# Attention setup folded into the recurrence's setup, and attention over raw context rows in the last stage

## The chip, the cores and the metric

One core of one Trainium2 chip. The metric is the device time of one launch in microseconds (us), median of several runs.

## The reference, cut to what matters

A decoder layer: an sLSTM stack (4 layers, 4 heads, a scan over 1024 positions), then cross-attention over 6404 context rows of 96 values with 16 heads of 64, then a top-1 mixture of 8 experts.

```python
# sLSTM, for each layer l in 0..3
x = x + _slstm_layer(_ln(x, ln1_w[l]), ...)       # 256 x 4 sequential steps of h, c, n, m
x = x + _ffn(_ln(x, ln2_w[l]), ff_up[l], ff_down[l])
# cross-attention
q = (x @ Wq).reshape(B, Nq, h, dh)                # h = 16, dh = 64
k = (context @ Wk).reshape(B, Nk, h, dh)          # Nk = 6404, context has 96 columns
v = (context @ Wv).reshape(B, Nk, h, dh)
scores = jnp.einsum('bqhd,bkhd->bhqk', q, k) * scale
attn = jax.nn.softmax(scores, axis=-1)
out = jnp.einsum('bhqk,bkhd->bqhd', attn, v).reshape(B, Nq, h * dh)
return out @ Wo + bo
```

## The kernel before

The recurrence runs as 38 chunks of 32 steps; in each step TensorE, ScalarE and VectorE pass a small state around, and other work is slotted in at given steps. A first block (`attention_prepare`) loads the attention weights and the context, forms for each head Wq·Wk (`qk_w`) and Wv·Wo (`vo_w`), and turns the context to keys; a second block, the recurrence's setup, follows behind a barrier. In the first 10 chunks keys and values are projected per head (`ByHead`, 104 pieces of keys, 102 of values) and stored to DRAM as fp16 high and low parts. In the other 28 chunks the attention of the first 512 query rows runs beside the recurrence, on the context itself (`vals`, 97 columns wide) with `qk_w` and `vo_w`. The last 512 rows are done behind the recurrence by `attention_tail`, head by head: 16 heads of 51 key tiles, scores from the projected keys, exponentials split in a high part (`ph`) and a low part (`pl`), and for each tile four matmuls of `ph` with the head's values `vc` (64 high columns, a one, 64 low columns) and four of `pl` with its first 65 columns. The experts come last.

Of the kernel before, what the change touches and what calls it, by code (L numbers as in the profile page):

```python
# [14 lines left out]
P = 128  # L15
Q = 32
# [22 lines left out]
class Attention:  # L39
# [9 lines left out]
    def __init__(self, nc, ctx, ctx_inside, dims, blocks_inside):  # L49
# [19 lines left out]
        self.wo_t = sb("wo_t", [DHEAD, HEADS, D])  # L69
# [12 lines left out]
        self.wv_h = sb_inside("wv_h", [DC, HEADS * DHEAD], F16)  # L82
        self.wv_l = sb_inside("wv_l", [DC, HEADS * DHEAD], F16)
        self.vo_w = sb_inside("vo_w", [DC, HEADS, D])
        self.vals = sb_inside("vals", [P, KT, DC + 1])
        self.qk_w = sb_inside("qk_w", [P, HEADS, DC])
# [17 lines left out]


def attention_prepare(nc, at, ctx_in, w):

    D, HEADS, DHEAD, NK, DC, KT, N = at.D, at.HEADS, at.DHEAD, at.NK, at.DC, at.KT, at.N
    full = (KT - 1) * P
    with ExitStack() as ctx:  # L110
        def sb(name, shape, dt=F32):
            return ctx.enter_context(nc.sbuf_tensor(name, shape, dt))

        def ps(name, shape, dt=F32):
            return ctx.enter_context(nc.psum_tensor(name, shape, dt))

        sems = []

        def sem(name):
            s = ctx.enter_context(nc.semaphore(name))  # L120
            sems.append(s)
            return s

        ctx_f = sb("ctx_f", [P, KT, DC])
        wq_sb = sb("wq_sb", [P, HEADS * DHEAD])
        wk_sb = sb("wk_sb", [DC, HEADS * DHEAD])
        wv_sb = sb("wv_sb", [DC, HEADS * DHEAD])
        wo_sb = sb("wo_sb", [DHEAD, HEADS, D])
        wt = sb("wt", [DHEAD, 2, 3, P])
        KP = [ps(f"KP{i}", [P, 512]) for i in range(3)]  # L130
        WT = [ps(f"WT{i}", [P, 512]) for i in range(2)]
        WP = [ps(f"WP{i}", [P, 512]) for i in range(2)]
        d_ctx, d_wt, d_post = sem("d_ctx"), sem("d_wt"), sem("d_post")
        c_zero, c_ident, c_one, w_t, w_tc, w_p, w_pc, k_t, k_hi, k_tc, c_pick, w_hi = (
            sem(n) for n in ("c_zero", "c_ident", "c_one", "w_t", "w_tc", "w_p", "w_pc", "k_t", "k_hi", "k_tc", "c_pick", "w_hi"))
        with nc.Block() as block:
            @block.sync
            def _(sp):
                for dst, src in ((wq_sb[:, :], w["Wq"]), (wk_sb[:, :], w["Wk"]), (wv_sb[:, :], w["Wv"]),
                                 (wo_sb[:, :, :], w["Wo"].rearrange("(h i) n -> i h n", i=DHEAD))):  # L140
                    sp.dma_start(dst, src).then_inc(d_wt, 16)
                sp.wait_ge(c_zero, 1)
                sp.dma_start(ctx_f[:, 0:KT - 1, :], ctx_in[0:full, :].rearrange("(j p) d -> p j d", p=P)).then_inc(d_ctx, 16)
                sp.dma_start(ctx_f[0:at.LAST, KT - 1, :], ctx_in[full:NK, :]).then_inc(d_ctx, 16)
                sp.dma_start(at.post_w[:, :], w["post_w"].unsqueeze(0).broadcast_to([P, D])).then_inc(d_post, 16)
                sp.wait_ge(d_post, 16)

            @block.gpsimd
            def _(pool):
                pool.memset(ctx_f[:, KT - 1, :], 0.0).then_inc(c_zero, 1)  # L150
                pool.memset(at.identa[:, :], 0.0).then_inc(c_one, 1)
                pool.wait_ge(c_one, 1)
                pool.affine_select(out=at.identa[:, :], in_=at.identa[:, :], compare_op=ALU.not_equal, fill=1.0,
                                   base=0, pattern=[[-1, P]], channel_multiplier=1).then_inc(c_ident, 1)
                pool.memset(at.vals[:, :, DC:DC + 1], 1.0)
                pool.memset(at.ln_prob[:, :], at.LN_PROB)
                pool.memset(at.neg_half[:, :], -0.5)
                pool.memset(at.o_sb[:, :], 1.0)
                pool.memset(at.qh[:, :, :], 0.0)
                pool.memset(at.ql[:, :, :], 0.0)  # L160

            @block.scalar
            def _(a):
                s = nc.scalar
                a.wait_ge(d_wt, 16 * 4)
                for i in range(2):
                    s.activation(at.wq_d[:, :, i * DHEAD:(i + 1) * DHEAD], wq_sb[:, :].rearrange("p (h d) -> p h d", h=HEADS),
                                 ACT.Copy, scale=at.QK_SCALE * float(DHEAD) ** -0.5)
                s.activation(at.wk_h[:, :], wk_sb[:, :], ACT.Copy)
                s.activation(at.wv_h[:, :], wv_sb[:, :], ACT.Copy).then_inc(w_hi, 1)  # L170
                s.activation(at.wo_t[:, :, :], wo_sb[:, :, :], ACT.Copy, scale=1.0 / at.C_SCALE)
                a.wait_ge(d_ctx, 32)
                s.activation(at.vals[:, :, 0:DC], ctx_f[:, :, :], ACT.Copy, scale=at.C_SCALE)
                for j in range(0, KT, 4):
                    n = min(4, KT - j)
                    a.wait_ge(k_t, j // 4 + 1)
                    s.activation(at.keys_h[0:DC, j * P:(j + n) * P], KP[(j // 4) % 3][0:DC, 0:n * P], ACT.Copy,
                                 scale=at.C_SCALE).then_inc(k_hi, 1)

            @block.tensor  # L180
            def _(pe):
                pe.wait_ge(c_ident, 1)
                pe.wait_ge(d_wt, 16 * 4)

                def turn(h):
                    cols = slice(h * DHEAD, (h + 1) * DHEAD)
                    if h >= 2:
                        pe.wait_ge(w_tc, h - 1)
                    b = WT[h % 2]
                    pe.transpose(b[0:DHEAD, 0:P], wq_sb[:, cols], at.identa[:, :])  # L190
                    pe.transpose(b[0:DHEAD, P:P + DC], wk_sb[:, cols], at.identa[0:DC, 0:DC])
                    pe.transpose(b[0:DHEAD, 2 * P:2 * P + DC], wv_sb[:, cols], at.identa[0:DC, 0:DC]).then_inc(w_t, 1)

                turn(0)
                for h in range(HEADS):
                    if h + 1 < HEADS:
                        turn(h + 1)
                    pe.wait_ge(w_tc, h + 1)
                    if h >= 2:
                        pe.wait_ge(w_pc, h - 1)  # L200
                    b = WP[h % 2]
                    pe.matmul(b[:, 0:DC], wt[:, h % 2, 0, :], wt[:, h % 2, 1, 0:DC], start=True, stop=True)
                    pe.matmul(b[0:DC, P:2 * P], wt[:, h % 2, 2, 0:DC], wo_sb[:, h, :], start=True, stop=True).then_inc(w_p, 1)
                pe.wait_ge(d_ctx, 32)
                for j in range(0, KT, 4):
                    b = KP[(j // 4) % 3]
                    if j >= 12:
                        pe.wait_ge(k_tc, j // 4 - 2)
                    for i in range(j, min(j + 4, KT)):
                        mm = pe.transpose(b[0:DC, (i - j) * P:(i - j + 1) * P], ctx_f[:, i, :], at.identa[:, :])  # L210
                    mm.then_inc(k_t, 1)

            @block.vector
            def _(dve):
                v = nc.vector
                v.memset(at.pick_den[:, :], 0.0).then_inc(c_pick, 1)
                dve.wait_ge(c_pick, 1)
                v.memset(at.pick_den[DC:DC + 1, :], 1.0)
                for h in range(HEADS):
                    dve.wait_ge(w_t, h + 1)  # L220
                    if h >= 2:
                        dve.wait_ge(w_p, h - 1)
                    v.tensor_copy(wt[:, h % 2, 0, :], WT[h % 2][0:DHEAD, 0:P])
                    v.tensor_copy(wt[:, h % 2, 1:3, 0:DC],
                                  WT[h % 2][0:DHEAD, P:3 * P].rearrange("p (a c) -> p a c", a=2)[:, :, 0:DC]).then_inc(w_tc, 1)
                    dve.wait_ge(w_p, h + 1)
                    v.tensor_scalar(at.qk_w[:, h, :], WP[h % 2][:, 0:DC], at.QK_SCALE * float(DHEAD) ** -0.5, None, ALU.mult)
                    v.tensor_scalar(at.vo_w[:, h, :], WP[h % 2][0:DC, P:2 * P], 1.0 / at.C_SCALE, None, ALU.mult).then_inc(w_pc, 1)
                v.memset(at.keys_h[DC:DC + 1, :], at.M_ONE)
                dve.wait_ge(d_wt, 16 * 4)  # L230
                dve.wait_ge(w_hi, 1)
                v.tensor_tensor(at.wk_l[:, :], wk_sb[:, :], at.wk_h[:, :], ALU.subtract)
# [2269 lines left out]
```

## Time and profile before

| what | value |
| --- | --- |
| median of 3 runs | 4542.35 us (4532.09 to 4545.08) |
| profiled execution, its own time and span | 4545.85 us, span 4544.1 us |
| PE, DVE, ACT, POOL busy over the span | 85%, 80%, 62%, 23% |
| stretch 3600 to 4000 us (in the tail): PE, DVE, ACT, POOL busy | 355.71, 328.16, 305.63, 325.68 us |
| granted PE clock: 0 to 60 us, 180 to 1000 us, 3600 to 4000 us | 1.00, 0.50, 0.99 |

The granted clock is a share of the full 2.4 GHz. The first state update of the recurrence is at 124.0 us; 364 of them lie between there and 1040.0 us, 2.52 us apart on average. The first load of the tail is issued at 3317.63 us.

### The profile page before, as it was taken

The page shows a single profiled execution, that of the slowest core. Times are in us where ns is not written, and L with a number is a line of the kernel's source. Part 1 is how long each engine was busy: PE and PEld are TensorE (multiplying, and loading weights), DVE is VectorE, ACT ScalarE, POOL GpSimd, SP SyncE. Part 2 cuts the span into 40 slices and gives each one's busy share as a digit, 9 for nine tenths or more (in the row PEclk, how much of TensorE's full clock was granted, in tenths as well). Part 3 has the DMA queues.
Part 4 walks back from the last instruction along what each step waited for, and adds up shares of the span by engine and source line. Part 5 has one row for each costly group of instructions (what it writes and reads, how often), then busy time and mean ns, then how long its engine had stood idle before and what let it go on. Part 6 is the DMA issues. An engine that isn't in the chain of part 4 may idle for free. (4 is left out here: it accounts for less than half of the span.)

```text
span 4544.1 us, 104550 instructions
## 1 busy us (share of the span) xinstructions
PE 3847.7 (85%) x37946; PEld 2067.0 (45%) x37946; DVE 3629.3 (80%) x15783; ACT 2821.0 (62%) x9013; POOL 1054.5 (23%) x1218
## 2 busy tenths in 40 slices
PE   3777777746999999999999999999958988889987
PEld 2334333333454454454454454454414555555545
DVE  4777888878888788888888888888668888878865
ACT  2555555543666666666666666666717777777774
POOL 1000000000000000000000000000028888788883
PEclk7555555555999999999999999999959999999998
DMA  2122122200000000000000000000041221222200
GB/s 64 65 71 66 65 75 70 77 6 3 3 4 3 3 4 2 4 4 2 3 2 2 4 2 2 3 2 2 3 116 38 75 75 47 66 75 58 55 23 24
DMA packets 92506, 144.25 MB, mean 32 GB/s; under 512 B 11956, under 2 KB 85492, under 8 KB 86836
## 3 DMA queue, kind: packets, MB, share of 16 engines
q1 hardware_dynamic: 91988, 137.57, 10.8%
q8 instruction: 298, 4.88, 0.5%
q14 instruction: 220, 1.80, 0.1%
HBM read 80.56 MB, written 55.77 MB: 30 GB/s over the span
## 5 line engine op out<-in xcount | busy, mean ns | idle before, releaser
L1270 PEld LDWEIGHTS G<-st,rec_w 128*128 128x128 f16 x19456 | 608.8, 100 | 895.5 <-DVE st L1430 856.5
L1694 POOL TENSOR_TENSOR plt<-pft,pht 128x512 f16<-128x512 f32 x765 | 876.5, 1171 | 241.6 <-DVE pht L1932 164.6
L1270 PE MATMUL G<-st,rec_w 128*128 128x1 f16 x19456 | 683.8, 165 | 287.5 <-DVE st L1430 268.4
L1222 PE MATMUL OA<-pf,vals 128*97 128x512 f32 (+1 forms) x1632 | 852.5, 603 | 0.7
L1166 ACT ACTIVATE st<-hb 32x16 f16<-32x16 f32 x1216 | 258.9, 213 | 704.4 <-DVE hb L1425 703.8
L267 DVE TENSOR_REDUCE mx<-MT 128x1 f32<-128x512 f32 (+1 forms) x832 | 521.1, 661 | 93.6 <-PE MT L1747 89.8
L1689 ACT ACTIVATE pft<-ST,ln_prob 128x512 f32<-128x512 f32 (+1 forms) x816 | 540.9, 687 | 68.0 <-PE ST L1769 67.7
L1146 ACT ACTIVATE pf<-SC,ln_prob 128x512 f32<-128x512 f32 (+1 forms) x816 | 560.7, 687 | 20.5
L267 DVE TENSOR_REDUCE mx<-MB 128x1 f32<-128x512 f32 (+1 forms) x832 | 537.6, 660 | 43.5 <-PE MB L259 29.0
L1687 ACT ACTIVATE pht<-ST,ln_prob 128x512 f16<-128x512 f32 x510 | 350.9, 688 | 262.0 <-PE ST L1769 256.5
L1157 ACT ACTIVATE tf<-G 32x16 f32<-32x16 f32 x1216 | 213.0, 175 | 356.9 <-PE G L1270 328.6
L1401 DVE SCALAR_TENSOR_TENSOR uu<-tf,cn 32x32 f32<-32x32 f32 x1216 | 213.8, 176 | 257.0 <-ACT tf L1157 246.5
L792 POOL TENSOR_SCALAR vare<-yvar 128x4 f32<-128x4 f32 x39 | 7.6, 194 | 1557.8 <-DVE yvar L904 1557.8
L1747 PE MATMUL MT<-kc,qd 128*128 128x512 f16 (+1 forms) x832 | 303.7, 392 | 59.8 <-DVE mx L267 59.7
L1817 PE MATMUL OT<-vc,pht 128*128 128x129 f16 (+1 forms) x3264 | 324.9, 223 | 20.2 <-DVE o_n L1888 19.1
L800 POOL TENSOR_SCALAR vare<-mv 128x1 f32<-128x1 f32 x78 | 15.0, 192 | 1399.9 <-DVE mv L810 1399.9
L1222 PEld LDWEIGHTS OA<-pf,vals 128*97 128x97 f32 (+1 forms) x1632 | 270.5, 167 | 149.7 <-issue 12.9
L1826 PEld LDWEIGHTS OT<-vc,plt 128*128 128x128 f16 (+1 forms) x3264 | 181.9, 98 | 324.7 <-POOL plt L1694 244.8
L259 PE MATMUL MB<-keys_h,qh 96*128 96x512 f16 (+1 forms) x832 | 302.1, 388 | 28.7 <-DVE mx L267 23.6
L1407 DVE RECIPROCAL rn<-cn 32x16 f32<-32x16 f32 x1216 | 293.0, 241 | 41.8
L1932 DVE CAST pht<-pft 128x512 f16<-128x512 f32 (+1 forms) x306 | 250.6, 819 | 85.5 <-ACT pft L1689 84.5
L252 PE MATMUL SC<-qh,keys_h 97*128 97x512 f16 (+1 forms) x816 | 316.4, 388 | 0.0
(365 smaller groups left out, 7259.8 us busy)
## 6 DMA issues: line engine op xcount, KB each, us to landing
vc<-scr_v SPq DMA_DIRECT2D x16, 1644.8 KB, 15.8
kc<-scr_k SPq DMA_DIRECT2D x32, 816.0 KB, 12.7
scr_v<-v_hl SPq DMA_DIRECT2D x24, 1032.0 KB, 5.6
scr_k<-k_hl SPq DMA_DIRECT2D x192, 128.0 KB, 1.7
k<-scr_k SPq DMA_DIRECT2D x16, 816.0 KB, 6.7
w<-in_L_ffn_W SPq DMA_DIRECT2D x16, 256.0 KB, 4.7
xin<-x SPq DMA_DIRECT2D x38, 48.0 KB, 1.8
scr_v<-v_hl SPq DMA_DIRECT2D x2, 774.0 KB, 5.2
```

The lines of the kernel that those rows point to most:

```text
L252: return pe.matmul(bank[0:k, :], at.keys_h[:, keys], at.qh[:, unit, :], start=False, stop=True)
L259: return pe.matmul(bank[:, 0:a1 - a0], at.qh[0:at.DC, unit, i * P:(i + 1) * P], at.keys_h[0:at.DC, a0:a1], start=True, stop=True)
L267: return at.nc.vector.tensor_reduce(at.mx[:, i, c:c + 1], bank[:, 0:a1 - a0], AX_X, ALU.max)
L1146: s.activation(pf[0:rows, tile % 2, :], SC[tile % 2][0:rows, :], ACT.Exp, scale=1.0 / at.S_SCALE, bias=at.ln_prob[0:rows, 0:1]).then_inc(p ...
L1222: pe.matmul(OA[0:at.DC + 1, :], at.vals[0:rows, i, :], pf[0:rows, tile % 2, :], start=(i == 0), stop=(i == KT - 1)).then_inc(pv_done, 1)
L1270: mm = pe.matmul(g[:, t, c:c + 1], rec_w[:, c, :], st[:, c:c + 1], start=False, stop=(c == C - 1), skip_group_check=True)
L1407: v.reciprocal(rn[:, :], cn[:, 1, :]).then_inc(o_and_r, 1)
L1687: s.activation(ph[0:k, t % NP_, :], SC[t % NS][0:k, :], ACT.Exp, scale=1.0 / at.S_SCALE, bias=at.ln_prob[0:k, 0:1])
L1689: s.activation(pf[0:k, t % NP_, :], SC[t % NS][0:k, :], ACT.Exp, scale=1.0 / at.S_SCALE, bias=at.ln_prob[0:k, 0:1]).then_inc(p_done, 1)
L1694: return eng.tensor_tensor(pl[0:k, t % NP_, :], pf[0:k, t % NP_, :], ph[0:k, t % NP_, :], ALU.subtract)
L1747: pe.matmul(MB[done % 2][:, 0:a1 - a0], qd[:, h % NK_, i * P:(i + 1) * P], kc[:, h % NK_, a0:a1], start=True, stop=True).then_inc(m_done, 1)
L1817: pe.matmul(OA[i // 2][:, (i % 2) * 256:(i % 2) * 256 + VC], ph[0:k, t % NP_, i * P:(i + 1) * P], vc[0:k, g % 2, j, :], start=(j == 0 and ...
```

## The change

`attention_prepare` is gone. Its loads (now issued by ScalarE's queue), the key transposes and the constants are in the setup block of the recurrence, whose loads are in another order and whose transposes have two banks instead of one. The products `qk_w` and `vo_w` are formed one head at a time in chunk steps of the first 10 chunks (48 steps: turn, qk, vo), as are the scaled query weights. Values are no longer projected per head nor stored. The context is split once, in 9 chunk steps, into high and low parts in `vals_c` (96 high columns, a one, 96 low columns), which stays in SBUF; the tail multiplies all heads' probabilities with it and projects with `vo_w` (96 rows) instead of `wo_t` (64 rows).

```diff
-        self.wo_t = sb("wo_t", [DHEAD, HEADS, D])
+        self.vals_c = sb("vals_c", [P, KT, 2 * DC + 1], F16)
+        self.vo_w = sb("vo_w", [DC, HEADS, D])
...
-def attention_prepare(nc, at, ctx_in, w):
...
-class ByHead:
-    PLACES = (0, 1, 2, 3, 4, 5, 7, 8, 11, 12, 13, 14, 15, 18, 19, 20, 21, 25, 28, 30, 31)
...
+class WeightsByHead:
+    PLACES = (3, 5, 6, 9, 23)
+    T_SPLIT, SPLIT_TILES, T_QUERY = 29, 6, 27
...
+class KeysByHead:
+    PLACES = (0, 2, 4, 7, 8, 11, 12, 15, 18, 19, 21)
...
@@ setup of the recurrence: scalar, tensor and vector queues
-                    a.wait_ge(d_w, 16 * (12 + L))
+                    full = (KT - 1) * P
+                    a.dma_start(at.wk_sb[:, :], wa["Wk"]).then_inc(d_wk, 16)
+                    a.wait_ge(c_zero, 1)
+                    a.dma_start(ctx_f[0:at.LAST, KT - 1, 0:at.DC], ctx_in[full:at.NK, :]).then_inc(d_ctx, 16)
+                    a.dma_start(ctx_f[:, 0:KT - 1, 0:at.DC], ctx_in[0:full, :].rearrange("(j p) d -> p j d", p=P)).then_inc(d_ctx, 16)
...
+                    for j in range(0, KT, 4):
+                        n = min(4, KT - j)
+                        a.wait_ge(k_t, j // 4 + 1)
+                        s.activation(at.keys_h[0:at.DC, j * P:(j + n) * P], KP[j // 4 % 4][0:at.DC, 0:n * P], ACT.Copy,
+                                     scale=at.C_SCALE).then_inc(k_hi0, 1)
+                    s.activation(at.vals[:, :, 0:at.DC], ctx_f[:, :, 0:at.DC], ACT.Copy, scale=at.C_SCALE)
...
-                            last = pe.transpose(TG[:, g, :], nat[:, l, g, :], ident[:, :])
+                            last = pe.transpose(TG[l % 2][:, g, :], nat[:, l, g, :], ident[:, :])
...
+                    for j in range(0, KT, 4):
+                        keys_low(j)
...
@@ chunk steps of the first 10 chunks: tensor queue
-                                    pe.matmul(out, at.keys_l[:, rows], at.wv_h[:, cols], start=True, stop=False)
-                                    pe.matmul(out, at.keys_h[0:at.DC, rows], at.wv_l[:, cols], start=False, stop=False)
-                                    pe.matmul(out, at.keys_h[0:at.DC, rows], at.wv_h[:, cols], start=False,
-                                              stop=True).then_inc(k_full, 1)
...
+                                if what == "turn":
+                                    if h:
+                                        pe.wait_ge(w_turned, h)
+                                    pe.transpose(MB[0][0:at.DHEAD, 0:P], at.wq_sb[:, cols], ident[:, :])
...
-        chunks(0, FIRST, by_head=ByHead(at, FIRST, CH))
+        chunks(0, FIRST, by_head=KeysByHead(at, FIRST, CH), weights=WeightsByHead(at, FIRST, CH))
...
@@ attention_tail
-    VC = 2 * DHEAD + 1
+    VC = 2 * DC + 1
...
-                sp.dma_start(vc[:, h % 2, :, :], values_by_head[h, :, :, :]).then_inc(d_vc[h % 2], 16)
...
-                    sp.wait_ge(pv_done, KT * (g + 1))
-                    load_values(g + 2)
...
                         pe.matmul(OA[i // 2][:, (i % 2) * 256:(i % 2) * 256 + VC], ph[0:k, t % NP_, i * P:(i + 1) * P],
-                                  vc[0:k, g % 2, j, :], start=(j == 0 and i % 2 == 0), stop=False, skip_group_check=True)
+                                  at.vals_c[0:k, j, :], start=(j == 0 and i % 2 == 0), stop=False, skip_group_check=True)
...
-                        mm = pe.matmul(OA[i // 2][:, (i % 2) * 256:(i % 2) * 256 + DHEAD + 1], pl[0:k, t % NP_, i * P:(i + 1) * P],
-                                       vc[0:k, g % 2, j, 0:DHEAD + 1], start=False, stop=(j == KT - 1), skip_group_check=True)
+                        mm = pe.matmul(OA[i // 2][:, (i % 2) * 256:(i % 2) * 256 + DC + 1], pl[0:k, t % NP_, i * P:(i + 1) * P],
+                                       at.vals_c[0:k, j, 0:DC + 1], start=False, stop=(j == KT - 1), skip_group_check=True)
```

## Rows read from the trace of the kernel before

**Rows 1.** Timeline of the setup: start us, duration us, engine, line, operation, idle before.

```profile
66.31 1.81 POOL L632 MEMSET nat<- 128x2048 f32 x1 [60.58 <-POOLq L243]
...
108.05 1.28 ACT L995 ACT_TABLE_LOAD   x1 [14.96 <-PEq L596]
```

**Rows 2.** Timeline of TensorE over one tile of the tail.

```profile
3702.48 0.29 PE L1826 MATMUL OT<-vc,plt 128*128 128x65 f16 x4
3702.61 0.38 PE L1747 MATMUL MT<-kc,qd 128*128 128x512 f16 x1
3702.82 0.39 PE L1817 MATMUL OT<-vc,pht 128*128 128x129 f16 x4
3703.05 0.38 PE L1768 MATMUL ST<-qd,kc 128*128 128x512 f16 x1
```

**Rows 3.** Groups by line and shape, 3600 to 4000 us: busy us, mean ns, idle before.

```profile
L1817 PE MATMUL OT<-vc,pht 128*128 128x129 f16 x1192 | 118.4, 223 | 8.3 <-DVE o_n L1888 7.9 <-DVE pht L1932 0.4
...
L1747 PE MATMUL MT<-kc,qd 128*128 128x512 f16 x286 | 102.8, 388 | 19.7 <-DVE mx L267 19.6
```

More of the change, by code:

```diff
@@ L103, in rows @@
         return self.LAST if j == self.KT - 1 else P
-def attention_prepare(nc, at, ctx_in, w):
[L108 to L232, printed above, removed]
-                v.tensor_tensor(at.wv_l[:, :], wv_sb[:, :], at.wv_h[:, :], ALU.subtract)
-                for j in range(0, KT, 4):
-                    n = min(4, KT - j)
-                    dve.wait_ge(k_hi, j // 4 + 1)
-                    v.scalar_tensor_tensor(out=at.keys_l[:, j * P:(j + n) * P], in0=KP[(j // 4) % 3][0:DC, 0:n * P],
-                                           scalar=at.C_SCALE, in1=at.keys_h[0:DC, j * P:(j + n) * P],
-                                           op0=ALU.mult, op1=ALU.subtract).then_inc(k_tc, 1)
-        nums = sorted(x.num for x in sems)
-        assert nums == list(range(nums[0], nums[0] + len(nums)))
-        nc.gpsimd.sem_clear(range(nums[0], nums[0] + len(nums)))
-        nc.all_engine_barrier()
@@ L427, in __init__ @@
         assert len(self.load) == len(self.store) == len(ends)
-class ByHead:
-    PLACES = (0, 1, 2, 3, 4, 5, 7, 8, 11, 12, 13, 14, 15, 18, 19, 20, 21, 25, 28, 30, 31)
+class WeightsByHead:
+    PLACES = (3, 5, 6, 9, 23)
+    T_SPLIT, SPLIT_TILES, T_QUERY = 29, 6, 27
+    def __init__(self, at, chunks, chunk_steps):
+        steps = [("turn", "qk", "vo")[i % 3] for i in range(3 * at.HEADS)]
+        places = [c * chunk_steps + p for c in range(chunks) for p in self.PLACES]
+        assert len(steps) <= len(places) and chunks * self.SPLIT_TILES >= at.KT
+        self.at_step = {s: (what, i // 3) for i, (s, what) in enumerate(zip(places, steps))}
+        self.split = {c * chunk_steps + self.T_SPLIT: (c * self.SPLIT_TILES, min((c + 1) * self.SPLIT_TILES, at.KT))
+                      for c in range(chunks) if c * self.SPLIT_TILES < at.KT}
+        self.query = {c * chunk_steps + self.T_QUERY: (2 * c, 2 * c + 2) for c in range(at.HEADS // 2)}
@@ L434 @@
+class KeysByHead:
+    PLACES = (0, 2, 4, 7, 8, 11, 12, 15, 18, 19, 21)
     T_STORE = 18
-    TILES_A_STORE = 4
     def __init__(self, at, chunks, chunk_steps):
-        self.chunk_steps = chunk_steps
-        self.keys = [(pair, a0, min(a0 + 512, at.KT * P)) for pair in range(at.HEADS // 2) for a0 in range(0, at.KT * P, 512)]
-        self.values = [(j0 // self.TILES_A_STORE, half, j, j == min(j0 + self.TILES_A_STORE, at.KT) - 1)
-                       for j0 in range(0, at.KT, self.TILES_A_STORE) for half in range(2)
-                       for j in range(j0, min(j0 + self.TILES_A_STORE, at.KT))]
-        self.n_keys, self.total = len(self.keys), len(self.keys) + len(self.values)
-        self.v_stores = 2 * -(-at.KT // self.TILES_A_STORE)
-        places = [c * chunk_steps + p for c in range(chunks) for p in self.PLACES]
-        assert self.total <= len(places)
-        self.at_step = {s: i for i, s in enumerate(places[:self.total])}
@@ L449, in in_chunk @@
-    def in_chunk(self, chunk, late):
-        return [i for s, i in self.at_step.items()
-                if s // self.chunk_steps == chunk and (s % self.chunk_steps >= self.T_STORE) == late]
-def slstm_stage(nc, x, w, scratch_in, scratch_out, dims, at, first_row, xa_out, keys_out, values_out):
+        self.pieces = [(c * 512, min(c * 512 + 512, at.KT * P)) for c in range(-(-at.KT * P // 512))]
+        total = at.HEADS // 2 * len(self.pieces)
+        places = [c * chunk_steps + p for c in range(chunks) for p in self.PLACES]
@@ new lines, in __init__, with item, before_store, after_store @@
+        assert total <= len(places)
+        self.at_step = {s: i for i, s in enumerate(places[:total])}
+        self.total = total
+    def item(self, i):
+        pair, c = divmod(i, len(self.pieces))
+        return pair, *self.pieces[c]
+    def before_store(self, chunk, chunk_steps):
+        return [i for s, i in self.at_step.items() if s // chunk_steps == chunk and s % chunk_steps < self.T_STORE]
+    def after_store(self, chunk, chunk_steps):
+        return [i for s, i in self.at_step.items() if s // chunk_steps == chunk and s % chunk_steps >= self.T_STORE]
@@ L577, in slstm_stage @@
             time_w = sb2("time_w", [P, Q])
-            TG = c2.enter_context(nc.psum_tensor("TG", [P, 4, P], F32))
+            ctx_f = at.vals
+            TG = [c2.enter_context(nc.psum_tensor(f"TG{i}", [P, 4, P], F32)) for i in range(2)]
+            KP = [c2.enter_context(nc.psum_tensor(f"KP{i}", [P, 512], F32)) for i in range(4)]
+            d_ctx, d_wk, d_att, d_ln = sem("d_ctx"), sem("d_wk"), sem("d_att"), sem("d_ln")
+            c_zero, c_one, wk_hi, k_t, k_hi0, k_tc = (sem(n) for n in ("c_zero", "c_one", "wk_hi", "k_t", "k_hi0", "k_tc"))
             d_nat = sem("d_nat")
@@ L596, in slstm_stage @@
             with nc.Block() as block:
-                N_W = 0
+                N_W = 10 + L
                 @block.sync
                 def _(sp):
-                    nonlocal N_W
+                    for c in range(3):
+                        sp.dma_start(rnat[c * Q:(c + 1) * Q, :, :, :],
+                                     w["rker"].rearrange("l h d g o -> d (l h) g o")).then_inc(d_rec, 16)
+                    for dst, src in ((ln1_w[:, :], w["ln1_w"].rearrange("l d -> d l")),
+                                     (conv_w[:, :, :], w["conv_w"].rearrange("l d k -> d l k"))):
+                        sp.dma_start(dst, src, allow_slow_non_contiguous=True).then_inc(d_ln, 16)
                     sp.wait_ge(z_nat, 1)
-                    n = 0
                     for g, name in enumerate(("wi", "wf", "wz", "wo")):
@@ L649, in _ @@
                                            channel_multiplier=1).then_inc(z_pick, 1)
+                    pool.memset(at.vals[:, :, at.DC:at.DC + 1], 1.0)
+                    pool.memset(at.vals_c[:, :, at.DC:at.DC + 1], 1.0)
+                    pool.memset(at.ln_prob[:, :], at.LN_PROB)
+                    pool.memset(at.neg_half[:, :], -0.5)
+                    pool.memset(at.o_sb[:, :], 1.0)
+                    pool.memset(at.qh[:, :, :], 0.0)
+                    pool.memset(at.ql[:, :, :], 0.0)
+                    pool.memset(at.pick_den[:, :], 0.0).then_inc(c_one, 1)
+                    pool.wait_ge(c_one, 1)
+                    pool.memset(at.pick_den[at.DC:at.DC + 1, :], 1.0)
+                    pool.memset(at.keys_h[at.DC:at.DC + 1, :], at.M_ONE)
                 @block.scalar
@@ L730, in _, with keys_low @@
                                     rec_w[2 * Q:3 * Q, :, :], ALU.subtract)
+                    dve.wait_ge(d_wk, 16)
+                    dve.wait_ge(wk_hi, 1)
+                    v.tensor_tensor(at.wk_l[:, :], at.wk_sb[:, :], at.wk_h[:, :], ALU.subtract)
+                    def keys_low(j):
+                        n = min(4, KT - j)
+                        dve.wait_ge(k_hi0, j // 4 + 1)
+                        v.scalar_tensor_tensor(out=at.keys_l[:, j * P:(j + n) * P], in0=KP[j // 4 % 4][0:at.DC, 0:n * P],
+                                               scalar=at.C_SCALE, in1=at.keys_h[0:at.DC, j * P:(j + n) * P],
+                                               op0=ALU.mult, op1=ALU.subtract).then_inc(k_tc, 1)
+                    for j in range(0, KT, 4):
+                        keys_low(j)
+                    dve.wait_ge(d_w, 16 * N_W)
                     for g, part in enumerate(GATE_PART):
@@ L742, in _ @@
                     v.tensor_tensor(gate_b[2 * Q:2 * Q + C, :, :], bias_r[:, :, :], bias_l[:, :, :], ALU.subtract)
+        G = [ps(f"G{i}", [P, CH, C]) for i in range(2)]
+        TP = ps("TP", [P, 512])
+        U, T2 = TP[:, 0:2 * UP], TP[:, 2 * UP:2 * UP + P]
         pf = sb("pf", [P, 2, at.N])
+        k_hl = sb("k_hl", [P, 2, 2, 512], F16)
         SC = [ps(f"SC{i}", [P, 512]) for i in range(2)]
@@ L766, in slstm_stage @@
         d_blk, d_xa = sem("d_blk"), sem("d_xa")
+        w_turn, w_turned, w_qk, w_vo, w_kept, v_hi = (
+            sem(n) for n in ("w_turn", "w_turned", "w_qk", "w_vo", "w_kept", "v_hi"))
         k_full, k_hi, k_low = sem("k_full"), sem("k_hi"), sem("k_low")
         d_keys = [sem(f"d_keys{i}") for i in range(2)]
-        d_vals = [sem(f"d_vals{i}") for i in range(2)]
-        def value_parts(by_head, i):
-            group, half, j, _ = by_head.values[i - by_head.n_keys]
-            store, slot = 2 * group + half, j % by_head.TILES_A_STORE
-            b = store % 2
-            return (store, b, v_hl[:, b, :, slot, 0:at.DHEAD], v_hl[:, b, :, slot, at.DHEAD + 1:],
-                    SC[i % 2][:, :].rearrange("p (h d) -> p h d", d=at.DHEAD))
         def bc(ap, n):
@@ L1020, in slstm_stage, with chunks @@
         nc.all_engine_barrier()
-        def chunks(base, count, plan=None, by_head=None):
+        def chunks(base, count, plan=None, by_head=None, weights=None):
             with nc.Block() as block:
@@ L1028, in _, with store_keys @@
                 def _(sp):
-                    def store(i):
-                        if i < by_head.n_keys:
-                            pair, a0, a1 = by_head.keys[i]
-                            for part, ready in ((0, k_hi), (1, k_low)):
-                                sp.wait_ge(ready, i + 1)
-                                sp.dma_start(keys_out[part, 2 * pair:2 * pair + 2, :, a0:a1].rearrange("a d k -> (a d) k"),
-                                             k_hl[:, i % 2, part, 0:a1 - a0]).then_inc(d_keys[i % 2], 16)
-                        elif by_head.values[i - by_head.n_keys][3]:
-                            group, half, j, _ = by_head.values[i - by_head.n_keys]
-                            j0, b = group * by_head.TILES_A_STORE, half % 2
-                            heads = slice(half * (at.HEADS // 2), (half + 1) * (at.HEADS // 2))
-                            sp.wait_ge(k_low, i + 1)
-                            sp.dma_start(values_out[heads, :, j0:j + 1, :].rearrange("h p t c -> p h t c"),
-                                         v_hl[:, b, :, 0:j + 1 - j0, :]).then_inc(d_vals[b], 16)
+                    def store_keys(i):
+                        pair, a0, a1 = by_head.item(i)
+                        for part, ready in ((0, k_hi), (1, k_low)):
+                            sp.wait_ge(ready, i + 1)
+                            sp.dma_start(keys_out[part, 2 * pair:2 * pair + 2, :, a0:a1].rearrange("a d k -> (a d) k"),
+                                         k_hl[:, i % 2, part, 0:a1 - a0]).then_inc(d_keys[i % 2], 16)
                     for p in range(count):
                         if by_head:
-                            for i in by_head.in_chunk(p, False):
-                                store(i)
+                            for i in by_head.before_store(p, CH):
+                                store_keys(i)
                         new = xin[(p + 1) % 2]
@@ L1054, in _ @@
                         if by_head:
-                            for i in by_head.in_chunk(p, True):
-                                store(i)
+                            for i in by_head.after_store(p, CH):
+                                store_keys(i)
                         if plan and p in plan.load:
@@ new lines, in _ @@
+                            if weights and n - 1 in weights.at_step:
+                                what, h = weights.at_step[n - 1]
+                                if what == "turn":
+                                    a.wait_ge(w_turn, h + 1)
+                                    s.activation(at.w_turned[:, h % 2, :], MB[0][0:at.DHEAD, 0:P + 2 * at.DC], ACT.Copy).then_inc(w_turned, 1)
+                                elif what == "qk":
+                                    a.wait_ge(w_qk, h + 1)
+                                    s.activation(at.qk_w[:, h, :], MB[1][:, 0:at.DC], ACT.Copy,
+                                                 scale=at.QK_SCALE * float(at.DHEAD) ** -0.5).then_inc(w_kept, 1)
+                                else:
+                                    a.wait_ge(w_vo, h + 1)
+                                    s.activation(at.vo_w[:, h, :], MB[1][0:at.DC, 0:D], ACT.Copy,
+                                                 scale=1.0 / at.C_SCALE).then_inc(w_kept, 1)
@@ new lines, in _ @@
+                            if weights and n - 1 in weights.split:
+                                j0, j1 = weights.split[n - 1]
+                                s.activation(at.vals_c[:, j0:j1, 0:at.DC], at.vals[:, j0:j1, 0:at.DC], ACT.Copy).then_inc(v_hi, 1)
+                            if weights and n - 1 in weights.query:
+                                h0, h1 = weights.query[n - 1]
+                                for i in range(2):
+                                    s.activation(at.wq_d[:, h0:h1, i * at.DHEAD:(i + 1) * at.DHEAD],
+                                                 at.wq_sb[:, h0 * at.DHEAD:h1 * at.DHEAD].rearrange("p (h d) -> p h d", d=at.DHEAD),
+                                                 ACT.Copy, scale=at.QK_SCALE * float(at.DHEAD) ** -0.5)
@@ L1281, in _ @@
                                 i = by_head.at_step[n]
+                                pair, a0, a1 = by_head.item(i)
+                                cols = slice(pair * P, (pair + 1) * P)
                                 if i >= 2:
                                     pe.wait_ge(k_low, i - 1)
[L1284 to L1299 removed]
@@ new lines, in _ @@
+                                out = SC[i % 2][:, 0:a1 - a0]
+                                pe.matmul(out, at.wk_l[:, cols], at.keys_h[0:at.DC, a0:a1], start=True, stop=False)
+                                pe.matmul(out, at.wk_h[:, cols], at.keys_l[:, a0:a1], start=False, stop=False)
+                                pe.matmul(out, at.wk_h[:, cols], at.keys_h[0:at.DC, a0:a1], start=False,
+                                          stop=True).then_inc(k_full, 1)
+                            if weights and n in weights.at_step:
+                                what, h = weights.at_step[n]
+                                cols = slice(h * at.DHEAD, (h + 1) * at.DHEAD)
+                                if what == "turn":
+                                    if h:
+                                        pe.wait_ge(w_turned, h)
+                                    pe.transpose(MB[0][0:at.DHEAD, 0:P], at.wq_sb[:, cols], ident[:, :])
+                                    pe.transpose(MB[0][0:at.DHEAD, P:P + at.DC], at.wk_sb[:, cols], ident[0:at.DC, 0:at.DC])
+                                    pe.transpose(MB[0][0:at.DHEAD, P + at.DC:P + 2 * at.DC], at.wv_sb[:, cols],
+                                                 ident[0:at.DC, 0:at.DC]).then_inc(w_turn, 1)
+                                elif what == "qk":
+                                    pe.wait_ge(w_turned, h + 1)
+                                    if h:
+                                        pe.wait_ge(w_kept, 2 * h)
+                                    pe.matmul(MB[1][:, 0:at.DC], at.w_turned[:, h % 2, 0:P], at.w_turned[:, h % 2, P:P + at.DC],
+                                              start=True, stop=True).then_inc(w_qk, 1)
+                                else:
+                                    pe.wait_ge(w_kept, 2 * h + 1)
+                                    pe.matmul(MB[1][0:at.DC, 0:D], at.w_turned[:, h % 2, P + at.DC:P + 2 * at.DC], at.wo_sb[:, h, :],
+                                              start=True, stop=True).then_inc(w_vo, 1)
@@ L1595, in attention_tail @@
         d_k2 = [sem(f"d_k2{i}") for i in range(2)]
-        d_vc = [sem(f"d_vc{i}") for i in range(2)]
         uses = ["turn", ("q", 0), ("q", 1), ("row", 0)]
```

143 lines of the change are left out of this document (64 added, 79 removed).

## The prediction

> The change acts in three places, and two of them pull against each other.
>
> Setup, a serial stretch. Attention's block ends and the recurrence's setup begins at 66.31 us; that setup ends at 108.05 [rows 1]. Merged, the 42 us of the second block stay at most, part of them were waits for loads that now start at once, and the key pieces come in: 13 on VectorE at about 0.69 us, and 7 us of scaling on ScalarE. I expect the recurrence to start near 47 us instead of 108: 60 us less, all on the path.
>
> First 10 chunks, bound by the round trip of a step at half clock. 102 value pieces go, 48 small weight steps and 9 splits come. Steps with a piece took 2.3 to 2.55 us, those without 2.3, so little of the removed work was on the path: 5 us less.
>
> The tail. Four matmuls of 129 columns took 0.23 us and four of 65 took 0.13 [rows 2]. At 193 and 97 columns, in proportion to the columns, that is 0.34 and 0.17: 0.14 us more per tile, 114 us over 816 tiles if TensorE always set the pace. A tile took 400/298 = 1.34 us [rows 3], while TensorE's back-to-back tile with one max is 1.0; it waits in between for VectorE's max and for the low parts, and a slower TensorE takes some of these waits away. I count 65%: 74 us more, with slightly wider reads of the sums. The values' loads no longer stand among the first key loads: 3 us less.
>
> Sum: -60 -5 -3 +74 = +6 us, 4548 us.
>
> The strongest way to the other side: the waits in the tail absorb two thirds of the added columns, since all four engines are busy at most nine tenths there; then the tail grows by 38 us only and the kernel ends at 4512 us.
>
> Range 4502 to 4590. Chances: faster 0.34, within 0.3% 0.27, slower 0.39.

## The result, and the profile after

The changed kernel took 4467.21 us, median of 4 runs (4453.61 to 4476.13), against 4539.14 us (4532.09 to 4545.08) of the kernel before timed beside it: 0.984 of the time, 95% interval 0.981 to 0.987, 72 us less. The forecast was 4548 us.

The profiled execution after took 4467.14 us, span 4465.4. One row each of the state `hb` gives the first and the last of the 1216 steps of the recurrence. This is the timeline by tile, the kernel before and then the kernel after (minimum, median and maximum ns, then first and last start in us).

```profile
L1425 DVE SCALAR_TENSOR_TENSOR hb<-ww,cn x1216: 161/163/192, 124.0 to 3292.6; 32x16 f32<-32x16 f32 x174
```

```profile
L1367 DVE SCALAR_TENSOR_TENSOR hb<-ww,cn x1216: 161/163/190, 67.7 to 3188.7; 32x16 f32<-32x16 f32 x174
```

With the start of step 320, at 929.7 us before and 836.3 us after, they cut both spans into four stages:

| stage | before | after | difference |
| --- | --- | --- | --- |
| setup, to the first state update | 124.0 | 67.7 | -56.4 |
| first 10 chunks | 805.6 | 768.6 | -37.0 |
| the other 28 chunks (code unchanged) | 2362.9 | 2352.4 | -10.5 |
| tail and experts, from the last update to the end | 1251.5 | 1276.7 | +25.2 |
| span | 4544.1 | 4465.4 | -78.7 |

The unchanged third stage took 2352.0 to 2364.2 us in seven profiles of kernels with the same code there, so its 10 us are scatter and no effect of the change. It makes the gap between the two profiles wider than the 72 us between the medians.

The setup after, in the timeline (start, duration, engine, line, operation, idle before); these rows answer to [rows 1]:

```profile
0.90 1.80 POOL L509 MEMSET nat<- 128x2048 f32 x1
...
22.67 1.54 PE L574 MATMUL TG<-identa,nat 128*128 128x128 f32 x6 [22.67 <-DMA nat<-in_L_attn_wo]
...
51.66 0.29 DVE L733 BATCH_NORM_STATS2 stats<-xin 128x6 f32<-128x128 f32 x1 [4.43 <-PEq L473]
```

The clearing of `nat`, which stood at 66.31 us before, is at 0.90 us, and the block ends at 51.7 us instead of 108. TensorE waits 22.67 us for the gate weights, longer than before, while VectorE and ScalarE do little else; then VectorE is busy to 47 us. In the kernel before, VectorE began on the gate weights only behind this row, at 90.17 us, after a wait for the last load of the second block:

```profile
90.17 0.17 DVE L704 TENSOR_SCALAR ln_g<-ln_w 128x4 f32<-128x4 f32 x1 [13.41 <-DMA gn_w<-in_L_attn_gn_w]
```

The tail after: TensorE over a tile, which answers to [rows 2], and the groups that answer to [rows 3] (of the whole span here):

```profile
3700.64 0.34 PE L1758 MATMUL OT<-vals_c,plt 128*128 128x97 f16 x4
3700.81 0.38 PE L1681 MATMUL MT<-kc,qd 128*128 128x512 f16 x1
3701.03 0.50 PE L1749 MATMUL OT<-vals_c,pht 128*128 128x193 f16 x4
3701.37 0.38 PE L1702 MATMUL ST<-qd,kc 128*128 128x512 f16 x1
```

```profile
L1749 PE MATMUL OT<-vals_c,pht 128*128 128x193 f16 (+1 forms) x3264 | 414.4, 250 | 20.9 <-DVE o_n L1820 20.9
...
L1681 PE MATMUL MT<-kc,qd 128*128 128x512 f16 (+1 forms) x832 | 301.9, 393 | 23.3 <-DVE mx L130 20.6
```

Four high matmuls now take 0.34 us (3701.03 to 3701.37) where they took 0.23, and four low ones 0.17 where they took 0.13, just in proportion to their columns. The shortest tiles, those without a maximum (5% quantile of the distance between two groups of high matmuls), went from 0.789 to 0.943 us, 0.154 more; the mean distance went from 1.31 to 1.34 us. The Trainium skill, page "TensorE: Matmul & The Clock Gate", section "Wait — 56ns, not 53.3ns?", gives N / 2.4 GHz plus 2.5 ns from one matmul's start to the next at the full clock, 0.33 us for four of 193 columns; this trace agrees with its 0.34.

The waits of the middle of the tail (the view of waits; us in total, times, longest), before (3460 to 4460 us):

```profile
PEld OT L1826 <- POOL plt L1694: 229.4, 490, 2.1
...
DVE mx L267 <- PE MT L1747: 82.2, 156, 1.9
...
PEld MT L1747 <- DVE mx L267: 71.6, 106, 1.0
...
PE MT L1747 <- DVE mx L267: 47.9, 104, 0.9
PE OT L1826 <- POOL plt L1694: 42.9, 120, 1.6
```

and after (3355 to 4382 us):

```profile
DVE mx L130 <- PE MT L1681: 101.3, 183, 2.3
PEld OT L1758 <- POOL plt L1628: 73.4, 161, 1.9
...
PEld MT L1681 <- DVE mx L130: 35.2, 91, 0.8
...
PE MT L1681 <- DVE mx L130: 11.7, 35, 0.5
...
PE OT L1758 <- POOL plt L1628: 9.5, 29, 1.4
```

TensorE's matmuls waited 90.8 us for VectorE's maxima and GpSimd's low parts (47.9 + 42.9), and wait 21.2 us now (11.7 + 9.5). VectorE's wait for TensorE grew instead.

Last, the distance from one state update to the next, averaged over chunks, by step of the chunk. "Keys" are chunks 0 to 4 before, "values" chunks 6 to 8 before, "after" chunks 1 to 8 after, "empty" is chunk 10 of the kernel after, which carries no pieces and still runs at the low clock (75.4 us in all; 75.5 before). Steps not listed agree within 0.08 us.

```
step      keys  values  after  empty     step      keys  values  after  empty
 1        2.62   2.48   2.33   2.30      14        2.61   2.49   2.30   2.30
 2        2.57   2.44   2.31   2.30      15        2.65   2.65   2.30   2.30
 3        2.65   2.49   2.45   2.30      20        2.64   2.44   2.45   2.30
 4        2.62   2.57   2.30   2.30      21        2.55   2.48   2.31   2.33
 5        2.70   2.49   2.30   2.30      24        2.38   2.37   2.38   2.58
 6        2.57   2.58   2.30   2.30      26        2.47   2.50   2.30   2.30
 9        2.30   2.30   2.86   2.31      28        3.04   3.05   2.30   2.30
12        2.66   2.66   2.64   2.30      30        3.26   3.36   2.41   2.41
13        2.74   2.66   2.66   2.30      31        2.57   2.54   2.42   2.38
```

Pieces before stood at steps 0-5, 7, 8, 11-15, 18-21, 25, 28, 30 and 31. Steps 0, 7, 8, 11, 18, 19 and 25 are no longer for it; 28 and 30 are longer by 0.74 and 0.84 us, the runs 1 to 5 and 12 to 15 by about 0.3 us a step in the key chunks. Steps 6 and 26 are longer too, and carry no piece: a part of the price falls one step behind it. Steps 10 and 17 take 3.03 and 2.87 us in every chunk, with pieces or without.

By the sums of the chunks, the five that carried keys before took 28.6 us more than five empty ones, and the five that carried values 22.5 us more.

### The profile page after: what moved, and what is told of

The parts are those of the page before. It is cut to its first block and busy times, and to the rows that moved or that the text cites. A ratio compares the mean times of both kernels' runs of the same rounds, so it can differ in the third digit from the quotient of the medians.

```text
span 4465.4 us, 103569 instructions
## 1 busy us (share of the span) xinstructions
PE 3802.2 (85%) x37640; PEld 2172.8 (49%) x37640; DVE 3556.4 (80%) x15622; ACT 2778.4 (62%) x8980; POOL 1054.2 (24%) x1219
## 5 line engine op out<-in xcount | busy, mean ns | idle before, releaser
L1749 PE MATMUL OT<-vals_c,pht 128*128 128x193 f16 (+1 forms) x3264 | 414.4, 250 | 20.9 <-DVE o_n L1820 20.9
L1749 PEld LDWEIGHTS OT<-vals_c,pht 128*128 128x128 f16 (+1 forms) x3264 | 286.5, 99 | 116.0 <-issue 28.9
L1758 PEld LDWEIGHTS OT<-vals_c,plt 128*128 128x128 f16 (+1 forms) x3264 | 223.6, 99 | 241.5 <-POOL plt L1628 78.4
L1703 PE MATMUL ST<-q,k 65*128 65x512 f16 (+1 forms) x816 | 316.7, 388 | 0.0
```

Of the source, the lines that this page charges most:

```text
L1703: pe.matmul(SC[t % NS][0:k, :], k2[:, g % 2, keys], q2[:, g % NK_, :], start=False, stop=True).then_inc(s_done, 1)
L1749: pe.matmul(OA[i // 2][:, (i % 2) * 256:(i % 2) * 256 + VC], ph[0:k, t % NP_, i * P:(i + 1) * P], at.vals_c[0:k, j, :], start=(j == 0 and ...
```

## Why a piece costs at one step and not at another: the timelines

A piece passes through three engines. TensorE forms it behind the recurrence matmuls of its step, ScalarE copies its high part behind its own part of that step, and VectorE subtracts to get the low part one step later. Each of the three can hold up the recurrence, and each did.

At step 30 before there were six gate matmuls of the next chunk and a key piece (TensorE's timeline):

```profile
441.18 0.59 PE L1270 MATMUL G<-st,rec_w 128*128 128x1 f16 x16 [0.60 <-DVE st L1430]
441.63 1.47 PE L881 MATMUL G<-gx,gate_w 128*128 128x32 f32 x6
442.91 0.61 PE L1288 MATMUL SC<-keys_h,wk_l 96*128 96x512 f16 x1
443.32 0.63 PE L1289 MATMUL SC<-keys_l,wk_h 96*128 96x512 f16 x1
443.75 0.63 PE L1290 MATMUL SC<-keys_h,wk_h 96*128 96x512 f16 x1
444.17 0.61 PE L1270 MATMUL G<-st,rec_w 128*128 128x1 f16 x16
```

The gates take 1.28 us (441.63 to 442.91) and the piece 1.26. The next recurrence matmuls start at 444.17 with no wait of their own: they had stood in the queue, 2.99 us after the last ones. So recurrence matmuls that depend on nothing in a piece start behind it. The Trainium skill, page "PSUM — Partial Sum Buffer", section "Engine vs sequencer instructions", says that matmuls start in program order; these rows agree with it. After, the same gates stand alone:

```profile
368.21 0.58 PE L1201 MATMUL G<-st,rec_w 128*128 128x1 f16 x16 [0.39 <-DVE st L1372]
368.66 1.47 PE L806 MATMUL G<-gx,gate_w 128*128 128x32 f32 x6
370.54 0.59 PE L1201 MATMUL G<-st,rec_w 128*128 128x1 f16 x16 [0.41 <-DVE st L1372]
```

2.33 us apart, and TensorE waits for the state again. In a run of neighbouring pieces another thing happens. These are TensorE's rows at step 4 before:

```profile
376.02 0.59 PE L1270 MATMUL G<-st,rec_w 128*128 128x1 f16 x16 [0.31 <-DVE st L1430]
377.15 0.61 PE L1288 MATMUL SC<-keys_h,wk_l 96*128 96x512 f16 x1 [0.55 <-DVE k_hl L1439]
377.55 0.63 PE L1289 MATMUL SC<-keys_l,wk_h 96*128 96x512 f16 x1
377.98 0.63 PE L1290 MATMUL SC<-keys_h,wk_h 96*128 96x512 f16 x1
378.48 0.59 PE L1270 MATMUL G<-st,rec_w 128*128 128x1 f16 x16
```

There are two banks, so the piece waits for VectorE's read of the piece two before it, 0.55 us here, and ends late, at 378.61. The recurrence matmuls are not late: they start at 378.48, 0.06 us after VectorE's last write of the state. What is late is ScalarE, whose copy of the piece stands ahead of its next tanh:

```profile
378.17 0.21 ACT L1166 ACTIVATE st<-hb 32x16 f16<-32x16 f32 x1 [0.75 <-DVE hb L1425]
378.91 0.60 ACT L1176 ACTIVATE k_hl<-SC 128x512 f16<-128x512 f32 x1 [0.53 <-DMA scr_k<-k_hl]
379.53 0.17 ACT L1157 ACTIVATE tf<-G 32x16 f32<-32x16 f32 x1
```

The tanh starts 1.05 us after the first recurrence matmul, where it takes 0.63 with nothing in the way. The copy had waited for the piece, and then, by the profile, for the store of the piece two before it, which frees the half of `k_hl` that it writes. So it was in the run 1 to 5 of the key chunks: on the average of each step the copy began 0.30 to 0.37 us after the piece's end, with that store as the releaser in 21 of 25 cases, and the next tanh came 0.21 to 0.39 us late. The value pieces have other buffers; in the same steps their copies began 0.04 us after the piece's end, and the tanh came 0.03 to 0.19 us late. No run changed the number of buffers, so the shares of store and bank are not separated.

The third way is VectorE's, and it stayed. This is step 13 of a chunk of the changed kernel:

```profile
330.19 0.70 DVE L864 SCALAR_TENSOR_TENSOR gq<-gq,gs 128x168 f32<-128x168 f32 x2
330.81 0.68 DVE L1380 TENSOR_TENSOR k_hl<-SC,k_hl 128x512 f16<-128x512 f32 x1
330.84 0.17 ACT L1072 ACTIVATE tf<-G 32x16 f32<-32x16 f32 x1 [0.72 <-PE G L1201]
...
331.41 0.17 DVE L1343 SCALAR_TENSOR_TENSOR uu<-tf,cn 32x32 f32<-32x32 f32 x1
```

The tanh is there at 331.01, but VectorE still subtracts, behind a product of its own, and takes the recurrence up at 331.41. Steps 12 and 13 cost 0.34 and 0.36 us in the changed kernel, hardly less than before, and step 20 costs 0.15; at steps 6 and 26 before it was the same engine.

Over a chunk, against the empty one, the key chunks before lost 1.1 us by recurrence matmuls that started late, 3.5 us by a first tanh that started late behind ScalarE's copy, and 1.1 us by VectorE's late start, 5.7 in all (step 24, where the empty chunk itself is 0.2 us the longer, is counted in). For the value chunks these are 1.2, 2.0 and 1.5 us, 4.7 in all. In the changed kernel they are 0.5 (at step 9, a weight step), 0.05 and 0.9 us, 1.4 in all.

## Experiments

All five start from the changed kernel; each was run once, with a profile. What is compared is the length of a stage, which the other stages' scatter does not touch. Where the code of a stage was left alone it came out at 768.3 to 768.6 us (first ten chunks, three profiles) and at 1269.2 to 1276.7 us, mean 1272.4 (tail, four profiles).

### Four key pieces moved to steps 25, 28, 30 and 31

```diff
-    PLACES = (0, 2, 4, 7, 8, 11, 12, 15, 18, 19, 21)
+    PLACES = (0, 2, 4, 7, 8, 11, 12, 25, 28, 30, 31)
```

> The changed kernel with four of the eleven key pieces of a chunk moved from steps 15, 18, 19, 21 to steps 25, 28, 30, 31, which the old kernel used as well. Nothing is added or left out. Theory 1 (what a piece costs depends on its step: beside the gate matmuls of the next chunk TensorE is full, and the next step's recurrence matmuls start late): the chunks that carry such pieces take about 1.8 us more each, 76.9 to 78.7 us, the first ten chunks 785 us instead of 769. Rival (a piece costs the same anywhere, and the gain came from having 102 fewer): no change, 769 us within 2.

Measured: 4487.86 us, first ten chunks 786.6 us, 18.0 more; full chunks went from 76.9 to 78.8. Steps 28 and 30 became 0.80 and 0.91 us longer than empty ones, steps 26 and 31 about 0.2. One such step in the timeline of this run:

```profile
369.63 0.58 PE L1201 MATMUL G<-st,rec_w 128*128 128x1 f16 x16 [0.59 <-DVE st L1372]
370.08 0.59 PE L881 MATMUL G<-kp,shift_w 128*128 128x512 f16 x1
370.46 0.90 PE L806 MATMUL G<-gx,gate_w 128*128 128x32 f32 x4
371.17 0.61 PE L1218 MATMUL SC<-keys_h,wk_l 96*128 96x512 f16 x1
...
372.43 0.61 PE L1201 MATMUL G<-st,rec_w 128*128 128x1 f16 x16
```

Not one piece was added, and the recurrence matmuls come 2.80 us apart, queued behind the piece. The cost belongs to the step; the rival falls. (Step 25 holds no gate matmuls and is no longer for its piece, whose price is the 0.2 us of step 26.)

### The same pieces at the old steps

```diff
-    PLACES = (0, 2, 4, 7, 8, 11, 12, 15, 18, 19, 21)
+    PLACES = (0, 1, 2, 3, 4, 5, 7, 8, 11, 12, 13, 14, 15, 18, 19, 20, 21, 25, 28, 30, 31)
```

> The changed kernel with its 104 key pieces put at the old kernel's 21 steps of a chunk, so that five chunks carry all of them and five carry none; the same work in all. Theory 1 (cost by step and by neighbour: gate steps are full, and in a run of neighbouring steps TensorE waits for VectorE's read of the piece two before): full chunks take 82 to 83 us, free ones 76 to 77, the first ten together 794 us, 25 more than the changed kernel. Rival (cost per piece): the sum stays at 769 us, five chunks at about 78 and five at 76.

Measured: 4497.85 us, first ten chunks 793.7 us, 25.1 more than the changed kernel: full chunks 81.9 to 84.2, free ones 75.7 to 76.6. Against ten empty chunks (10 x 75.45 = 754.5) the pieces cost 51.1 us before, 39.2 us with 102 fewer pieces at the old steps, and 14.1 us in the changed kernel. But these 25.1 us are not the price of the old places alone. The weight pieces stayed at steps 3, 5, 6, 9 and 23, so that steps 3 and 5 of a full chunk now hold two pieces, which neither the kernel before nor the changed one has. They take 3.37 and 3.24 us, against 2.65 and 2.70 with a key piece alone before: 6.3 us over five chunks. The expectation met the sum without having this term.

The chunks of the kernel before give the split without this run: five chunks of keys 28.6 us over empty ones, five of values 22.5. In the changed kernel the ten chunks are 14.1 us over empty ones, 5.2 of it for the weight products (last experiment), which leaves 8.9 for the keys. So by difference the values' removal gave 22.5 us, the new places of the keys 19.7, and the weight products took 5.2: 37.0 in all.

### The tail's columns back to the old widths

```diff
-    S, D, DC, KT, N, MX, UNITS, TILES = at.S, at.D, at.DC, at.KT, at.N, at.MX, at.UNITS_A_BLOCK, at.TILES
+    S, D, DC, KT, N, MX, UNITS, TILES = at.S, at.D, 64, at.KT, at.N, at.MX, at.UNITS_A_BLOCK, at.TILES
...
-                                  at.vals_c[0:k, j, :], start=(j == 0 and i % 2 == 0), stop=False, skip_group_check=True)
+                                  at.vals_c[0:k, j, 32:161], start=(j == 0 and i % 2 == 0), stop=False, skip_group_check=True)
...
-                                       at.vals_c[0:k, j, 0:DC + 1], start=False, stop=(j == KT - 1), skip_group_check=True)
+                                       at.vals_c[0:k, j, 32:97], start=False, stop=(j == KT - 1), skip_group_check=True)
```

> The changed kernel with the tail's matmuls of the values narrowed to the old widths, 129 and 65 columns (32 of the 96 context columns are left out of the last 512 rows, and the reads of the sums and the projection are narrowed with them); the values stay resident, with no loads of them. Theory 1 (the wider columns are all that lengthened the tail): from the last state update to the end 1251 us as in the old kernel, against 1277 in the changed one. Rival (columns cost clearly more and the removed loads gave part of it back): under 1235 us. If the columns hardly matter: it stays near 1277.

This kernel leaves out 32 of the 96 context columns. Measured: 4447.19 us, tail 1249.9 us, 22.5 less than the mean of the changed tail and 1.6 less than before. Its waits are the old ones again (3362 to 4362 us):

```profile
PE MT L1681 <- DVE mx L130: 46.8, 102, 0.9
PE OT L1758 <- POOL plt L1628: 43.9, 123, 1.6
```

The widths, those of the sums' reads and of the projection among them, account for the whole growth of the tail within its scatter. The loads of the values, with their stores 54 MB less traffic (144.3 to 90.3 MB), gave back nothing that stands out of the scatter.

### The high matmuls wider still

```diff
...
-                        pe.matmul(OA[i // 2][:, (i % 2) * 256:(i % 2) * 256 + VC], ph[0:k, t % NP_, i * P:(i + 1) * P],
-                                  at.vals_c[0:k, j, :], start=(j == 0 and i % 2 == 0), stop=False, skip_group_check=True)
+                        pe.matmul(OA[i // 2][:, (i % 2) * 256:(i % 2) * 256 + WIDE], ph[0:k, t % NP_, i * P:(i + 1) * P],
+                                  flat[0:k, j0(j):j0(j) + WIDE], start=(j == 0 and i % 2 == 0), stop=False, skip_group_check=True)
```

> The changed kernel with the tail's high matmuls 256 columns wide instead of 193 (the 63 more are the neighbouring tile's columns and are never read, so the output is the same): by the widths already seen, 129 to 193 and 65 to 97 columns, where a tile of TensorE's work grew from 0.79 to 0.94 us, 4 x 63 columns more are about 0.10 us per tile and 84 us over 816 tiles. Theory 1 (the first widening was cheap because TensorE then waited for VectorE and GpSimd, and those waits are now mostly used up): a much larger share is exposed than the 23 of 122 us of the first widening, 35 to 75 us more than the changed kernel's 1273 us of tail. Rival (only a fixed share, about a fifth, of TensorE's work is ever on the path in the tail): 14 to 20 us more.

Measured: 4510.87 us, tail 1312.3 us, 39.9 more than the mean of the changed tail. The shortest tiles went from 0.943 to 1.047 us, 85 us over 816 tiles, of which 47% showed; of the first widening, 0.154 x 816 = 126 us, 22.5 us or 18% had. The unchanged tails spread over 7 us, so the two shares are rough; they lie far apart even so. The waits of this run (3370 to 4430 us):

```profile
DVE mx L130 <- PE MT L1686: 165.4, 292, 2.5
...
PE OT L1763 <- POOL plt L1633: 5.0, 13, 1.4
PEld MT L1686 <- DVE mx L130: 4.9, 22, 0.5
```

TensorE hardly waits for VectorE now, and VectorE waits 165.4 us for TensorE. The share exposed grows as the slack goes; a fixed share of a fifth is refuted.

### The weight products back in the setup

```diff
-        self.at_step = {s: (what, i // 3) for i, (s, what) in enumerate(zip(places, steps))}
+        self.at_step = {}
...
+                    for h in range(at.HEADS):
...
+                        pe.matmul(WB[1][:, 0:at.DC], at.w_turned[:, h % 2, 0:P], at.w_turned[:, h % 2, P:P + at.DC],
+                                  start=True, stop=True)
+                        pe.matmul(WB[1][0:at.DC, P:2 * P], at.w_turned[:, h % 2, P + at.DC:P + 2 * at.DC], at.wo_sb[:, h, :],
+                                  start=True, stop=True).then_inc(y_p, 1)
...
```

> The changed kernel with the 16 heads' weight products formed again in the setup, behind the key pieces, and not in the chunk steps. Nothing is left out. Theory 1 (the setup's gain is mainly the serial products moved out of it, each head a round trip of 2.16 us in the old trace): the first state update comes 30 to 37 us later, at 98 to 105 us, and the first ten chunks are 5 to 8 us shorter, for the steps 3 and 9 that carry weight pieces take 0.15 and 0.56 us more than empty ones; the kernel is about 27 us slower than the changed one. Rival (the gain is the dropped barrier and the loads started at once, and the products would hide in the setup's waits): less than 10 us later.

Measured: 4493.02 us; first state update at 102.2 us, 34.5 later; first ten chunks 763.4 us, 5.2 less. Two heads of the chain (start, duration):

```profile
76.36 0.48 DVE L691 COPY w_turned<-WB 64x320 f32<-64x320 f32 x1 [0.22 <-PE WB L592]
...
78.77 0.48 DVE L691 COPY w_turned<-WB 64x320 f32<-64x320 f32 x1 [0.22 <-PE WB L592]
```

One head takes 2.41 us, of which TensorE is busy 1.84 and VectorE 0.94, in turns (2.16 us before, where two heads were under way at once). In the setup that stands on the path at full length; in chunk steps the same 16 heads cost 5.2 us. The rest of the setup's gain, 56.4 - 34.5 = 21.9 us, is left for the earlier loads (VectorE's wait of 13.41 us for the second block's last load is gone), the overlap of the key transposes with the recurrence's own setup, the barrier and the second transpose bank; no run separates these.

## Why the prediction was right and wrong

The kernel became 72 us faster (ratio 0.984, interval 0.981 to 0.987), and a change by +6 us, to 4548 us, was forecast. The sum set a gain in the setup against a cost in the tail, and both came, but two of its three main terms were mis-sized, and both errors went the same way. By stage, in the two traces: setup -56.4 us, first ten chunks -37.0, tail +25.2, and -10.5 of scatter in a stage whose code is the same.

**The main cause of the gain: the serial setup was dissolved.** Forecast -60 us, measured -56.4. The first state update came at 67.7 us instead of 124.0. Most of it is the 16 heads' weight products: put back into the setup alone, they moved the first update to 102.2 us, 34.5 later, and shortened the chunks by only 5.2 us. A chain of transpose, copy, product and copy lasts 2.41 us a head when it stands alone and costs 0.33 us a head (5.2 over 16) where it fills waits of a recurrence bound by its own round trip. The other 21.9 us of the setup came with earlier loads, overlap and one barrier less, which no run separates; VectorE itself had waited 13.41 us for the last load of the old second block.

**The first ten chunks: forecast -5 us, measured -37.0.** The step that failed was "steps with a piece took 2.3 to 2.55 us, those without 2.3, so little of the removed work was on the path". Averaged over chunks of 32 steps, steps with a key piece took up to 3.26 us, and steps 10 and 17, which had none, took 3.03 and 2.87. A piece of three matmuls (1.26 us at the granted clock of 0.50, which is 1.2 GHz) left its own step as long as it was at seven of the 21 places, cost about 0.3 us a step in runs of neighbouring key pieces, and 0.74 and 0.84 us at steps 28 and 30, which also hold gate matmuls of the next chunk (1.28 us at step 30). There the recurrence's next matmuls start at 2.99 us and not 2.33 after the last. In the runs of neighbours they start on time, and the next tanh is late instead, behind ScalarE's copy of a piece that came late or whose buffer was still being stored; and one step behind a piece VectorE's subtraction can hold up the recurrence, 0.35 us at steps 12 and 13, which is so in the changed kernel too.

Summed up, the five chunks that carried value pieces had cost 22.5 us over empty ones, and those that carried key pieces 28.6. Leaving out the values gave the 22.5 us. The weight products took 5.2 back (with them in the setup the ten chunks were that much shorter), and the rest, 19.7 us, is by difference the key pieces' new places. That places matter was tested by itself: with only four of a chunk's eleven key pieces moved to steps 25, 28, 30 and 31 the ten chunks took 786.6 us instead of 768.6. With all key pieces back at the old steps they took 793.7, 25.1 more, of which some 6 us come from steps that then held a key piece and a weight piece. The new places were made possible by the removal, since 206 pieces don't fit the cheap steps of ten chunks.

**The tail: forecast +74 us, measured +25.2.** The cost on TensorE was foreseen well: 0.14 us a tile forecast, 0.154 measured in the shortest tiles (0.789 to 0.943), 126 us over 816 tiles. What failed was the share of it that shows, taken as 65%. It was 18%: with the columns narrowed to the old widths (32 of the 96 context columns left out, the values still resident) the tail was 1249.9 us against a mean of 1272.4. TensorE had been waiting for VectorE's maxima and GpSimd's low parts, and those waits shrank from 90.8 to 21.2 us for its matmuls. The forecast knew of such waits (a tile took 1.34 us on the average and 1.0 back to back) and took them for the smaller part. Four engines, busy 76% to 89% of the time each (3600 to 4000 us of the kernel before), waited for one another in turn. The forecast's own strongest objection, that the waits absorb two thirds of the added columns, named the right mechanism, with too small a share even so. By it the kernel would have taken 4512 us; the chunks' gain took it beyond that. With that slack used, the next widening was dearer: with the high matmuls 256 columns wide, 85 us more on TensorE made the tail 39.9 us longer, 47%.

**The values' loads: forecast -3 us.** With the loads gone and the old widths the tail was 1.6 us shorter than before, within its scatter of 7 us, although the kernel moves 90.3 MB instead of 144.3. A gain of 3 us is neither shown nor excluded.

## What to carry to other kernels

In a loop bound by a round trip, ask of each slotted piece what else stands at that step in the queue of every engine that handles it, the copies behind the matmuls too, and measure each step over many turns against an empty turn: here the same pieces, keys and weights together, cost 14 us at well chosen steps and 39 us with the keys at the old ones. A price can fall one step behind the piece. Work that is a serial chain of small operations is worth moving out of a setup and into such steps even if it costs them something: 34.5 us against 5.2. Where several coupled engines are all 75% to 90% busy, the cost of more work on one is neither all nor nothing, and its first part is the cheapest: 18% of the first 126 us showed, 47% of the next 85.

## What the runs showed of the hardware that had not been expected

In the merged setup two VectorE casts became far longer than before (timeline of the kernel after, and the same casts before):

```profile
9.98 3.67 DVE L610 CAST pick<-pick_f 128x512 f16<-128x512 f32 x1
13.66 5.51 DVE L612 CAST gate_b<-time_w 32x32 f16<-32x32 f32 x1
...
13.46 5.67 POOL L536 MEMSET keys_h<- 1x6528 f16 x1
```

```profile
75.60 0.43 DVE L696 CAST pick<-pick_f 128x512 f16<-128x512 f32 x1
76.04 0.18 DVE L698 CAST gate_b<-time_w 32x32 f16<-32x32 f32 x1
```

3.67 us instead of 0.43, and 5.51 instead of 0.18. The second ends as GpSimd's clearing of one row of 6528 elements ends, at 19.1 us; the first spans the clearing of `qh` and `ql`. No run varied this, so the cause isn't shown by itself. The Trainium skill, page "GPSIMD Engine Reference", section "1. Specifications", says that GpSimd's SBUF interfaces are shared with VectorE and that there is contention with VectorE instructions in a two-port performance mode or with two SBUF inputs; the two rows would fit a two-port mode, but no row shows which mode a cast runs in. It cost nothing here, since VectorE then waited 3.95 us for the gate weights' transposes.

The granted clock was 0.50 over the first ten chunks both before and after, with TensorE busy 573 of 806 us before and 466 of 769 us after, so the pieces were always paid at the low clock, and taking work away changed nothing in that.
